# A recurrent kernel whose table stage is reordered and given more buffers, and whose program is written from a table of blocks

**Trace summary.** One profiled execution on the slowest core, in us unless ns is written; L12 is line 12 of the kernel. 1 busy time (PEld: TensorE's weight loads), 2 busy tenths in 40 slices (PEclk: granted clock), 3 DMA queues, 4 the chain that ended last, 5 costly groups with the idle time before them and its releaser, 6 DMA issues.

```text
span 1213.0 us, 17436 instructions
## 1 busy us (share of the span) xinstructions
PE 1065.7 (88%) x6040; PEld 803.5 (66%) x6040; DVE 802.0 (66%) x1491; ACT 693.0 (57%) x1203; POOL 761.4 (63%) x812
## 2 busy tenths in 40 slices
PE   6966777777777777787799999999999999999997
PEld 6953444444444444444488888888888888888875
DVE  6643655555555555555587788888888877777654
ACT  3442444444444444444367777777777788888643
POOL 0007777777777777777777777777777766666000
PEclk9998999999999999999999999999999999999999
DMA  8985666565656565666588899989999989999799
GB/s 283 358 255 152 176 166 174 168 175 166 175 168 175 166 175 168 175 166 176 158 248 290 286 295 294 296 293 296 294 296 293 297 287 305 305 305 306 270 355 320
DMA packets 127494, 294.28 MB, mean 243 GB/s; under 512 B 18096, under 2 KB 33456, under 8 KB 127408
## 3 DMA queue, kind: packets, MB, share of 16 engines
q0 software_dynamic: 51200, 157.34, 44.9%
q1 hardware_dynamic: 76208, 135.84, 32.4%
HBM read 171.30 MB, written 121.81 MB: 242 GB/s over the span
## 4 chain that ended last, share of the span: by engine, by line
PE 41%; POOL 36%; issue 12%; DMA 8%; DVE 2%; ACT 0%; SPq 0%; DVEq 0%; POOLq 0%; ACTq 0%
POOL gathered L342 36%; PE x_ps L487 5%; PE x_ps L489 5%; PE x_ps L488 5%; DMA out_dram<-logits 5%; PE r_ps L419 2%; PE z_ps L419 2%; PE r_ps L407 2%; DMA gate_table<-gates 2%; PE c_ps L407 2%; PE z_ps L407 2%; PE z_ps L423 2%; PE r_ps L420 2%; PE c_ps L420 2%; PE c_ps L423 2%
## 5 line engine op out<-in xcount | busy, mean ns | idle before, releaser
L342 POOL DMA_INDIRECT gathered<-gate_table,index x800 | 759.5, 949 | 362.6 <-issue 223.3
L592 ACT ACTIVATE gates<-r_ps,zr_bias 128x512 f32<-128x512 f32 (+1 forms) x250 | 151.0, 604 | 208.2 <-PE r_ps L414 168.3
L796 DVE SCALAR_TENSOR_TENSOR c_ps<-c_ps,bias_sb,gates 128x512 f32<-128x512 f32 (+1 forms) x250 | 162.7, 651 | 133.4 <-PE c_ps L414 101.8
L594 ACT ACTIVATE z_ps<-z_ps,zr_bias 128x512 f32<-128x512 f32 (+1 forms) x250 | 144.2, 577 | 180.9 <-PE z_ps L414 139.7
L801 DVE TENSOR_TENSOR kept<-z_ps,state 128x512 f32<-128x512 f32 (+1 forms) x250 | 145.2, 581 | 114.9 <-ACT z_ps L594 114.9
L407 PE MATMUL r_ps<-ident,gathered 128*128 128x128 f32 x800 | 109.8, 250 | 123.9 <-DMA gathered<-gate_table,index 123.9
L616 ACT ACTIVATE logits<-x_ps,nan_row 128x512 f32<-128x512 f32 (+1 forms) x300 | 197.3, 678 | 24.3 <-PE x_ps L489 23.4
L805 DVE SCALAR_TENSOR_TENSOR c_ps<-z_ps,gates 128x512 f32<-128x512 f32 (+1 forms) x250 | 147.6, 590 | 62.6 <-ACT gates L598 61.3
L407 PEld LDWEIGHTS r_ps<-ident,gathered 128*128 128x128 f32 x800 | 84.4, 140 | 145.2 <-DMA gathered<-gate_table,index 119.5
L808 DVE TENSOR_TENSOR state<-kept,c_ps 128x512 f32<-128x512 f32 (+1 forms) x250 | 145.5, 582 | 26.4 <-DVE c_ps L805 0.5
L598 ACT ACTIVATE gates<-c_ps,bias_sb 128x512 f32<-128x512 f32 (+1 forms) x250 | 149.7, 599 | 17.4 <-PE c_ps L407 17.0
(11 more groups left out here) (100 smaller groups left out, 1567.9 us busy)
## 6 DMA issues: line engine op xcount, KB each, us to landing
out_dram<-logits SPq DMA_DIRECT2D x192, 512.0 KB, 5.0
gate_table<-gates SPq DMA_DIRECT2D x24, 768.0 KB, 4.1
gathered<-gate_table,index POOLq DMA_INDIRECT x800
emb_rows<-in_L_rec_emb_table_dram SPq DMA_DIRECT2D x48, 256.0 KB, 4.8
out_dram<-logits SPq DMA_DIRECT2D x8, 213.0 KB, 4.1
logits<-in_r_input_ids_dram SPq DMA_DIRECT2D x1, 400.0 KB, 6.0
logits<-in_r_input_mask_dram SPq DMA_DIRECT2D x1, 400.0 KB, 6.5
gate_table<-gates SPq DMA_DIRECT2D x2, 192.0 KB, 9.2
```

Source lines behind the costliest of these rows:

```text
L342: nc.gpsimd.indirect_dma_start(gathered[:, q, n, :].bitcast(F32), None, table, bass.IndirectOffsetOnAxis(ap=index[:, g, n:n + 1], axis=0)) ...
L592: nc.scalar.activation(r_sb[:, b, 0:width], r_ps[:, b, 0:width], ACT.Sigmoid, bias=zr_bias[:, 1:2]).then_inc(s_r, 1)
L796: nc.vector.scalar_tensor_tensor(out=c_bank, in0=c_bank, scalar=bias_sb[:, 1, 2:3], in1=r, op0=ALU.add, op1=ALU.mult).then_inc(s_scaled, 1)
```

**Old kernel.**

| what | value |
|---|---|
| median of 3 runs | 1215.21 us (1214.33 to 1215.45) |
| the profiled execution's own time | 1215.06 us |
| its span, first to last instruction | 1213.0 us |
| PE, PEld, VectorE, ACT, POOL busy | 88%, 66%, 66%, 57%, 63% of the span |
| mean granted clock of TensorE | 0.988 of full speed |
| moved by DMA | 294.28 MB, mean 243 GB/s |
| gathers | 800, 949 ns each on POOL |

**Computes.**

```python
x = emb_table[input_ids]                     # [2048, 50, 128]; ids past the table are clamped to its last row
xp = einsum('bth,hk->btk', x, kernel) + b_i  # k = 3 x 128
def step(h, xt):                             # 50 times
    rec = h @ rec_kernel + b_r
    z = sigmoid(xz + rz); r = sigmoid(xr + rr)
    hh = tanh(xh + r * rh)
    return z * h + (1 - z) * hh
last = hs at the last unmasked position
logits = last @ emb_table.T
```

**Patch.** In the table stage the ragged chunk comes first, and the copies of its last row are stored right behind it; then the 24 whole chunks. There are four slots of embedding rows for eight, and four buffers of table rows, in memory of their own, for two. The index arithmetic stands behind chunks 1, 2, 3, 5 and 7, has 19 steps, and writes `index` by sequence tile and step in one instruction.

The rest of the program is written from a list of blocks and a list of logit pairs, made by `plan` from `schedule`. The order of blocks is the old one, as is the block that carries each vocabulary chunk or pair. Different are: the gather buffers are a ring of eight halves, each with a semaphore, so that half blocks take half a buffer; a block waits for the states of the block two before and of its own lane's earlier block, and a split block for the parts of its own lane's alone; a lane's first block (state zero) uses whole numbers, so that the parts of lanes 2 and 3 are not cleared; and every lane begins with the ragged columns.

```diff
+def schedule(T):
+    lanes = [(lane, 0, LANE) for lane in range(LANES)]
+    a, b = (3, 0, HALF), (3, HALF, HALF)
+    order = [lanes[0], lanes[1]] * T + [lanes[2], a, lanes[2], b] * (T // 2) + [a, b] * (T - T // 2)
+    return order, 2 * T, lambda g: g >= 2 * T, [range(0, 4), range(4, 6), range(6, 8)]
+def plan(T, chunks):
+    order, split_from, carries, groups = schedule(T)
+    RING = 8
...
+        slots = [(place + i) % RING for i in range(len(halves))]
+        freed = max(user[s] for s in slots)
...
+        blocks[g].split = g >= split_from and t > 0
...
-    SLOTS = 8
+    SLOTS = 4
+    STORES = 4
+    CHUNKS = [(FULL * CHUNK, REST)] + [(c * CHUNK, CHUNK) for c in range(FULL)]
...
-        gates = sb("gates", [P, 3, SETS, LANE])
-        kept = sb("kept", [P, SETS, LANE])
+        table_rows = sb("table_rows", [P, STORES, TPC, G])
...
 # SP
+            def store_rows(i):
+                k = i % STORES
+                sp.wait_ge(s_proj_dve, tiles_made(i + 1)[1])
+                sp.wait_ge(s_proj_act, tiles_made(i + 1)[1])
+                if i > 0:
+                    sp.dma_start(rows_at(table, i), table_rows[:, k]).then_inc(s_table[k], 16)
+                    return
+                for j, m in RAGGED:
+                    sp.dma_start(table[ragged_rows(j, m), :], table_rows[0:m, 0, j, :]).then_inc(s_table[0], 16)
+                j, m = RAGGED[-1]
+                last_row = table_rows[m - 1:m, 0, j, :].rearrange("p (a g) -> p a g", a=1)
+                sp.dma_start(table[V:V + COPIES, :].rearrange("(a n) g -> a n g", a=1),
+                             last_row.to_broadcast([1, COPIES, G])).then_inc(s_copies, 16)
+            for i in range(SLOTS):
+                load_rows(i)
...
+            for i in range(len(CHUNKS)):
+                if i + SLOTS < len(CHUNKS):
+                    sp.wait_ge(s_rowsT_ps, i + 1)
+                    load_rows(i + SLOTS)
+                store_rows(i)
...
 # POOL
+            for b in blocks:
+                if b.freed >= 0:
+                    pool.wait_ge(s_turned, b.freed + 1)
+                for _, slot, n, tile in tiles_of(b):
+                    nc.gpsimd.indirect_dma_start(
+                        tile_rows(slot, n).bitcast(F32), None, table,
+                        bass.IndirectOffsetOnAxis(ap=index[:, tile, b.t:b.t + 1], axis=0)).then_inc(s_gather[slot], 16)
...
 # PE
+            for i in range(len(CHUNKS)):
+                project(i)
+                if i + 2 < len(CHUNKS):
+                    transpose_rows(i + 2)
...
+            def step(g, b):
...
+                for slot, use in zip(b.slots, b.uses):
+                    pe.wait_ge(s_gather[slot], 16 * 2 * use)
+                pe.wait_ge(s_z, g + 1)
+                add_rows(r_bank, b, 1, True)
+                if b.t == 0:
+                    pe.wait_ge(s_start, 2 if b.lane < 2 else 4)
+                if g >= SETS:
+                    pe.wait_ge(s_state, max(b.prev, g - SETS) + 1)
+                if not b.split:
+                    add_state(r_bank, h, 1, False).then_inc(s_rec, 1)
...
+                else:
+                    pe.wait_ge(s_state_hi, blocks[b.prev].parts)
...
 # VectorE
+            between = {1: weights, 2: last_positions, 3: nan_rows, 5: token_rows, 7: behind_last}
+            table_low(0)
+            for i in range(len(CHUNKS)):
+                if i + 1 < len(CHUNKS):
+                    table_low(i + 1)
+                table_tiles(i)
+                if i in between:
+                    between[i]()
```

More of the change, by code:

```diff
@@ L20 @@
 COPIES = 128
+@dataclass
+class Block:
+    lane: int
+    c0: int
+    width: int
+    t: int
+    prev: int
+    slots: list
+    uses: list
+    freed: int
+    split: bool = False
+    parts: int = 0
+    vocab: int = -1
+    pair: int = -1
+@dataclass
+class Pair:
+    tile: int
+    v0: int
+    width: int
+    parts: int
+def schedule(T):
[3 more added lines that the diff above has]
+    return order, 2 * T, lambda g: g >= 2 * T, [range(0, 4), range(4, 6), range(6, 8)]
@@ L52, in gru_logits @@
     VP = V + V % 2
-    SLOTS = 8
-    ROUNDS = FULL // SLOTS
+    SLOTS = 4
+    STORES = 4
+    PUTS = 4
+    UPP = 2
     WHOLE = [(j, P) for j in range(TPC)]
     RAGGED = [(j, min(P, REST - j * P)) for j in range((REST + P - 1) // P)]
[L57 to L95, removed]
+    CHUNKS = [(FULL * CHUNK, REST)] + [(c * CHUNK, CHUNK) for c in range(FULL)]
     FREEZE = V + COPIES
+    assert H == P and B == LANES * LANE and len(RAGGED) == 2
+    blocks, pairs, BESIDE = plan(T, CHUNKS)
     table = nc.dram_tensor("gate_table", [FREEZE + 1, G], F32).ap()
@@ L200, in gru_logits, with tiles_at, width_at, rows_at @@
         s_unit = sem("s_unit")
[L201 to L216, removed]
+        s_copied = [sem(f"s_copied{j}") for j in range(UPP)]
+        s_out = [sem(f"s_out{p}") for p in range(PUTS)]
+        def tiles_at(i):
+            return RAGGED if i == 0 else WHOLE
+        def width_at(i):
+            return CHUNKS[i][1]
+        def rows_at(rows, i):
+            return rows[bass.ds(CHUNKS[i][0], CHUNK), :].rearrange("(p n) h -> p n h", n=TPC)
         def ragged_rows(j, m):
             return slice(FULL * CHUNK + j * P, FULL * CHUNK + j * P + m)
+        def tiles_made(i):
+            before = 0 if i == 0 else len(RAGGED) + TPC * (i - 1)
+            return before, before // 2
+        def stores_of(k, i):
+            return len(range(k, i, STORES)) + (len(RAGGED) - 1 if k == 0 and i > 0 else 0)
+        def tile_rows(slot, n):
+            return gathered[:, slot // 2, 2 * (slot % 2) + n]
+        def tiles_of(b):
+            first = b.lane * TPL + b.c0 // P
+            return [(n, b.slots[n // 2], n % 2, first + n) for n in range(b.width // P)]
+        def chunk_rows(i):
+            return emb[bass.ds(CHUNKS[i][0], CHUNK), :].rearrange("(n p) h -> p n h", p=P)
         block = ctx.enter_context(nc.Block())
@@ L248, in _ @@
[L248 to L267, removed]
@@ L305, in _ @@
[L305 to L314, removed]
+            for i in range(1, len(CHUNKS)):
+                sp.wait_ge(s_rowsT, i)
+                sp.dma_start(emb_rows[:, 0], chunk_rows(i)).then_inc(s_rows, 16)
@@ L654, in _ @@
+                act.wait_ge(s_turned, g + 1)
+                nc.scalar.activation(new, c_bank, ACT.Tanh, bias=bias_sb[:, 0, 2:3]).then_inc(s_cand, 1)
+                if b.pair >= 0 and b.width == LANE:
+                    for j in range(UPP):
+                        copy_unit(b.pair, j, x_ps[:, j])
+            for g, b in enumerate(blocks):
+                gate(g, b)
+            for u in range(BESIDE, len(pairs)):
+                copy_unit(u, 0, (x_ps, z_ps)[(u - BESIDE) % 2][:, 0])
         @block.vector
@@ L746, in place_halves @@
-            def place_halves():
-                second = index[:, QS * K2:QS * K3].rearrange("p (t b) n -> p b n t", b=4)
-                third = index[:, QS * K3:BLOCKS].rearrange("p (t b) n -> p b n t", b=2)
-                for half in range(2):
-                    n0 = 3 * TPL + half * (TPL // 2)
-                    n1 = n0 + TPL // 2
-                    place(second[:, 2 * half + 1, 0:TPL // 2], n0, n1, 0, K3 - K2)
-                    place(third[:, half, 0:TPL // 2], n0, n1, K3 - K2, T)
@@ L786, in update @@
-            def update(k, q, blk, meanwhile=None, behind=None):
-                g = k * QS + q
-                b = q % SETS
-                lane, c0, width = blk
-                h = state[:, lane, c0:c0 + width]
-                z, r, new, kept_b, c_bank = (t[:, b, 0:width] for t in (z_ps, r_sb, cand, kept, c_ps))
+                chained(nc.vector.scalar_tensor_tensor(out=index[:].rearrange("p n t -> p (n t)"), in0=flag_f,
+                                                       scalar=float(FREEZE), in1=row_f, op0=ALU.mult, op1=ALU.max))
@@ L850, in _ @@
[L850 to L859 removed]
+            for g, b in enumerate(blocks):
+                update(g, b)
+                if g == 3:
+                    for lane in range(2, 4):
+                        nc.vector.memset(state[:, lane], 0.0).then_inc(s_start, 1)
```

577 lines of the change are left out of this document (220 added, 357 removed).

**Predicted.** The table stage sets the gathers' start, and so everything behind it; DMA bytes were to bound its new form. Table stage -7.9 us and added waits +1.5 sum to -6.4: 1215.06 to 1208.7 us, 8-in-10 range 1201.5 to 1215.5.

**After the run.** Change in run time: -0.61%.

| | before | after |
|---|---|---|
| median of the runs | 1215.16 us (1214.33 to 1216.98) | 1206.88 us (1205.91 to 1208.87) |
| the profiled execution's own time | 1215.06 us | 1205.95 us |
| its span | 1213.0 us | 1204.1 us |
| first gather | 92.61 us | 83.85 us |

The ratio is 0.9939 [0.9927, 0.9951]: faster, by 8.3 us or 0.6%, clear of the noise. In the profiled executions the span is 8.9 us shorter, and 8.76 us of it stand ahead of the first gather. In the medians further down one execution of e1 (2378.98 us) and one of e6 (2535.68 us), about twice as long as all others, are left out.

What follows compares the result with a forecast made beforehand.

Steps and rivals of the forecast that it cites:

- the prediction's own sign: Table stage: the forecast is wrong if chunks keep a pitch of 2.54 us behind the copies; 2.86 was expected.
- the forecast case: Table stage paced by DMA bytes at 367 GB/s, first gather 7.9 us earlier, 1208.7 us in all; chance 0.50.
- first rival: Table stage: copies let others through, or the queue beats 367 GB/s, so PE paces: -13 us, 1203.5 us; chance 0.22.
- The copies in front: Start of table stage: the copies hold all DMA engines until 18.8 us; PE waits some 2 us at chunk 5.
- At 367 GB/s this is 2.86 us, more than PE's 2.54: Table stage: each chunk's load and store, 1.049 MB, take longer than PE's work, so DMA bytes set the pace.
- Nothing beside the bytes: Table stage: spreading the index arithmetic changes nothing, as queued stores keep DMA going while VectorE is away.
- The other end of that term: Table stage: without cover from queued stores, stalls from the index arithmetic cost some 4 us.
- 1.5 us for added waits on PE: Blocks from 600 us on: 200 added waits at 0 to 0.03 us each, a quarter of 6 us taken.
- The ring at 0: Gathers: eight half buffers for four blocks gain 0, 2.2 us at most; the rival case of 1201.5 us had chance 0.07.
- The unsplit first blocks at 0: First blocks of lane 2 and each half use unsplit matmuls where PE has 4.1 us to spare: 0.
- Every stage should have its old length to 2 us: From the first gather on: each later stage keeps its length within 2 us.
- The order of columns at 0: Logit writes in lanes 2 and 3: ragged chunk first, bytes unchanged, so 0, with one microsecond to either side.

Runs made afterwards that it cites:

- e1: The changed kernel with two buffers of table rows for its four, order and copies kept: 1214.74 us, ratio 0.9995 to the kernel before.
- e6: The changed kernel with four more waits on PE in each block from block 100 on, 600 in all: 1207.74 us, ratio 0.9943 to the kernel before.
- e3: The changed kernel with the 128 copies issued on ACT's DMA queue instead of SP's: 1208.72 us, ratio 0.9955 to the kernel before.

**Why the prediction was right, and where it was not.**

The time (1208.7 for 1206.88), its sign and its place were right. Its account of the table stage was not: two terms were wrong, in opposite directions, and nearly cancelled, so the closeness of the first gather is luck. By the prediction's own sign, a pitch of 2.54 us behind the copies, the forecast case did not come about. What came is the second half of its first rival, a queue faster than 367 GB/s with PE setting the pace, and more stall than that rival allowed for.

- **The copies in front: right.** Forecast were a hole of some 6 us from about 12 us on, DMA free again at 18.8, and PE waiting some 2 us at chunk 5. From 12 to 18 us the engines move 39 GB/s at a share of 0.89, and PE waits 2.97 us for load 5. The case in which the copies let others through is out, for a queue of their own too.
- **"At 367 GB/s this is 2.86 us, more than PE's 2.54": wrong.** Behind the stalls the pitch is 2.54 us (67.25 to 69.79) at 392 GB/s, and 403 with one stall less. The row of before with the same mix of loads and stores was limited by what it was asked for: the row at a share of 1.00 was read as a limit, and e1's two buffers lowered the rate again. Where the limit lies no run shows. This made the forecast of the stage too long: from chunk 5 at 24.40, 19 steps of 2.54 and the end's 6.77 give 79.4 us, and the kernel with the index arithmetic spread has its first gather at 79.23.
- **"Nothing beside the bytes" for the index arithmetic: wrong.** It has no cover. Six steps that wait for each other, behind chunk 5, delay VectorE's copies; PE waits 2.98 us, and then takes 1.1 us longer at the lower clock. Spreading the last nine steps gave 4.62 us. The other end of that term, 4 us on the slow side, was the right value. The rows of before were misread here as well: of the 9.8 us put down to waits for VectorE, PE's waits are 6.5 us (from 11.3 to 79.6 us), and behind the one of 3.31 us another 1.1 us went to the lower clock (0.50 from 28 to 30 us).
- **The first gather** thus came at 83.85 where 84.7 was forecast, 8.76 us earlier for 7.9: 5.3 us too much for the bytes (84.7 to 79.4), 4.5 too little for stalls.
- **1.5 us for added waits on PE: too much.** 600 more waits cost nothing visible, and the interval leaves the 200 less than a microsecond. With the term at zero and the first gather measured, the sum is 1215.06 - 8.76 = 1206.3 us for the profiled 1205.95.
- **The ring at 0: right as far as the runs tell.** POOL's waits for turned blocks are 49.1 us in before, not the 7.1 that the prediction read from 672 to 970 us alone. After, they are 27.4 us, and the time behind the first gather is the same to 0.14 us. Holding the ring back to four blocks made no difference to be told.
- **The unsplit first blocks at 0: right in the sum, but not nothing.** In before, PE waits 1.51 us for the high part of a state at block 100 (line below) and goes through the split matmuls; without that, block 100 comes 2.9 us earlier from the first gather on, and 1.8 to 3.2 us earlier in all eight changed kernels. By block 150 these scatter from 700.8 to 705.2 us, around the 702.66 of before, so that nothing of it can be told at the end. "Every stage should have its old length to 2 us" thus failed by this lead.
- **The order of columns at 0:** no run shows it by itself; the span after the first gather, 0.14 us shorter, leaves nothing to be seen.

```profile
601.65 0.76 PE L419 MATMUL r_ps<-state_hi,w_rec_hi 128*128 128x512 f32 x1 [1.51 <-DVE state_hi L781]
```

**What to carry to other kernels.**

A DMA share of 1 beside a rate is no proof that the rate is the limit: here shares from 0.95 to 1.01 stood beside 347 to 403 GB/s, and only another number of buffers told which it was. When a slow transfer is moved to the front of a stage, what it saves at the end is paid again as far as loads stand behind it; spread over the partitions it left no hole here, though the larger first chunk started PE 2.9 us later. A chain of small dependent steps between the copies of a pipeline did best here at one step a chunk, so that each fits into the copying engine's slack. And a forecast that comes out can be two errors that cancel: look at its signs, not only at its sum.

**What the runs showed of the hardware.**

128 copies of 1.5 KB read from one partition keep the 16 DMA engines busy (0.86 to 0.89 over 6 us) at 39 to 41 GB/s, and transfers of another queue hardly get past; the same bytes from 128 partitions let 228 GB/s flow. The Trainium skill, DMA: Bandwidth & Descriptors, section Issuing engines are not separate DMA queues, says that DMAs started by different engines run on the same 16 engines and interleave. That the engines are the same agrees with the unchanged hole; of an interleaving with the copies, 41 GB/s and a wait of 3.51 us for a load show little.

SP's own issues are held while this lasts. From SP's timeline after, a store's issue behind the copies takes 3.17 us, where the same issue at 39.73 us takes 0.32; the copies are the line at 9.91, and load 5 the one at 10.56. With the copies on ACT's queue (e3) that issue takes 3.66 us.

```profile
9.91 0.60 SPq L307 DMA_DIRECT2D gate_table<-table_rows  x1
10.56 0.59 SPq L294 DMA_DIRECT2D emb_rows<-in_L_rec_emb_table_dram  x1
12.44 3.17 SPq L301 DMA_DIRECT2D gate_table<-table_rows  x1
```

And the long stalls on PE cost more than their own length: behind 2.97 us of idle time the granted clock is 0.57 for some 4 us (1.2 GHz for most of them, 2.4 after), worth 1.5 us more; behind 2.98 us it is 0.50 from 34 to 36 us, worth 1.1.
